# Rounding of the quantised weights in the latent stage, the learned edges in two other stages, and a reordered expert loop, in an eight-core chain of four transformer layers

**Trace summary.** One profiled execution on the slowest core, in us unless ns is written; L12 is line 12 of the kernel. 1 busy time (PEld: TensorE's weight loads), 2 busy tenths in 40 slices (PEclk: granted clock), 3 DMA queues, 4 the chain that ended last, 5 costly groups with the idle time before them and its releaser, 6 DMA issues. The chain is left out here.

```text
span 1355.3 us, 15661 instructions; the slowest of 8 cores (1339.1 to 1355.3 us)
## 1 busy us (share of the span) xinstructions
PE 931.6 (69%) x5224; PEld 461.7 (34%) x5224; DVE 930.0 (69%) x1504; ACT 637.0 (47%) x1225; POOL 435.8 (32%) x376
## 2 busy tenths in 40 slices
PE   2687778883554777758895678888345868467557
PEld 1233343431121222225422244345244633245225
DVE  4557644665985899888876577678597877449530
ACT  2667534653562666644973544343033338534122
POOL 2522111212550455525643312200171059435100
PEclk9678788885777888878997979999766979879769
DMA  6100000102431011138311000000420024233100
GB/s 209 48 0 10 22 0 1 32 24 93 153 127 55 24 32 32 33 104 284 110 32 55 0 16 1 0 1 0 158 90 1 1 81 148 65 122 102 43 9 16
DMA packets 25377, 79.14 MB, mean 58 GB/s; under 512 B 4401, under 2 KB 6066, under 8 KB 20818
## 3 DMA queue, kind: packets, MB, share of 16 engines
q1 hardware_dynamic: 18882, 67.38, 15.3%
q10 hardware_dynamic: 6416, 10.76, 3.1%
HBM read 69.20 MB, written 0.52 MB: 51 GB/s over the span
## 5 line engine op out<-in xcount | busy, mean ns | idle before, releaser
L277 POOL TENSOR_SCALAR ss_below<-ss_unit 128x1024 uint8<-128x1024 f32 x256 | 289.0, 1129 | 540.8 <-PE psum L303 462.5
L300 PE MATMUL psum<-ss_stack,ss_minus 128*64 128x512 f16 x1024 | 242.7, 433 | 155.9 <-ACT ss_error L347 129.2
L383 DVE TENSOR_REDUCE ss_errors<-ss_error 128x16 f32<-128x1024 f32 x256 | 298.9, 1212 | 42.3 <-ACT ss_error L347 37.7
L347 ACT ACTIVATE ss_error<-psum 128x512 f32<-128x512 f32 x512 | 273.4, 609 | 83.9 <-PE psum L303 52.5
L303 PE MATMUL psum<-ss_below,ss_add 128*64 128x512 fp8e4 x1024 | 239.4, 426 | 0.0
L300 PEld LDWEIGHTS psum<-ss_stack,ss_minus 128*64 128x64 f16 x1024 | 71.4, 118 | 315.3 <-issue 249.8
L303 PEld LDWEIGHTS psum<-ss_below,ss_add 128*64 128x64 bf16 x1024 | 74.7, 120 | 32.0 <-issue 19.3
L729 PE MATMUL psum<-gat_probs_t,gat_feat 128*64 128x512 f32 (+1 forms) x128 | 56.0, 592 | 13.8 <-ACT gat_sum_t L813 13.8
L1845 PE MATMUL psum<-ident,qw_w 128*128 128x128 f32 x128 | 27.3, 404 | 46.1 <-DVE qw_w L1767 19.5
L1792 POOL TENSOR_SCALAR qw_clipped<-qw_level 128x2048 bf16<-128x2048 int8 x8 | 21.0, 2628 | 108.7 <-DVE qw_level L1814 108.6
L1714 DVE MAX8 th_top<-th_work 128x8 f32<-128x512 f32 x80 | 54.8, 685 | 0.0
(11 more groups left out here) (422 smaller groups left out, 1898.1 us busy)
## 6 DMA issues: line engine op xcount, KB each, us to landing
ss_w<-in_w_quantised SPq DMA_DIRECT2D x16, 512.0 KB, 4.1
ss_stack<-ss_halves ACTq DMA_DIRECT2D x64, 128.0 KB, 2.7
bf_whole<-in_d_w SPq DMA_DIRECT2D x8, 1024.0 KB, 7.3
qw_w<-in_w_quantised SPq DMA_DIRECT2D x8, 1024.0 KB, 14.2
lw_wq<-in_Wq SPq DMA_DIRECT2D x4, 1024.0 KB, 8.3
out_weights<-in_Wo SPq DMA_DIRECT2D x4, 1024.0 KB, 6.9
s_whole<-in_W0g SPq DMA_DIRECT2D x4, 1024.0 KB, 5.9
s_whole<-in_W1g SPq DMA_DIRECT2D x16, 256.0 KB, 2.7
```

Source lines behind the costliest of these rows:

```text
L277: self.nc.gpsimd.tensor_scalar(self.below[:, n % self.RING, :], self.unit[:, g % self.UNITS, :], -1.0 / (FIRST + s), QMAX, ALU.mult, ALU.a ...
L300: nc.tensor.matmul(acc[half(row), :], self.minus[:], self.stack[:, g % self.UNITS, row, at], start=True, stop=False)
L347: self.nc.scalar.activation(self.error[:, n % self.ERRORS, k * 512:(k + 1) * 512], self.psum[:, self.bank_of[2 * n + k], :], ACT.Square, b ...
L383: nc.vector.tensor_reduce(self.errors[:, g % 2, :, s], self.blocks(self.error[:, n % self.ERRORS, :]), AX.X, ALU.add).then_inc(self.summed, 1)
```

**Old kernel.**

| what | value |
|---|---|
| times of the kernel, three runs | 1361.17, 1408.17 and 1411.0 us (median 1408.17) |
| the profiled execution: its own time | 1357.05 us |
| its span on the slowest core (cores 1339.1 to 1355.3) | 1355.3 us |
| busy: TensorE, VectorE, ScalarE, GpSimd | 931.6 (69%), 930.0 (69%), 637.0 (47%), 435.8 us (32%) |
| mean granted TensorE clock, cores | 0.827 to 0.840 |
| HBM read | 69.20 MB |

**Reference program.**

```python
# layer 0 mixer: two graph-attention layers over 512 nodes, 8 heads (its masked softmax is touched only by a filler)
# layer 1 mixer: latent attention, 16 heads
# layer 1 ffn: both weights are quantised by blocks of 64 (16 scales are tried per block)
base = maximum(amax(abs(wb)), 1e-8) / 15
best_scale = ...                      # the shrink 0.4 .. 1.0 of base with the least squared error
deq = clip(round(wb / best_scale), -15, 15) * best_scale
h = maximum(x @ deq_fc.T, 0);  out = (h * h) @ deq_proj.T
# layer 2 ffn: 8 experts of 192, the best 2 of 8 weighted
out = einsum('eth,te->th', (silu(x @ gate) * (x @ up)) @ down, coeff)
# layer 3 mixer: does not use attention over x, only the context ctx
sim = (ctx @ Wq.T) @ (ctx @ Wk.T).T * const
threshold = top_k(sim, 153)[..., -1]
A = sigmoid(sim) * (sim >= threshold);  A = (A + A.T) * 0.5
x = x + tanh(g) * ((1 - gamma) * norm(x) + gamma * A)
# layer 3 ffn: x + tanh(g) * (gelu(norm(x) @ W0.T + b0) @ W1.T + b1)
```

**Patch.** The last eight rounds of the latent stage now round and clip the weights, as soon as the scale search is done: eight times a DMA of 1 MB, one VectorE product to int8 and two ScalarE Relus to clip. To end the search sooner its filler slots go from three to four a round. The quantised stage only scales those levels (one VectorE instruction a group) and turns them; it uses no GpSimd and no weight DMA, and the projections and similarities of the learned edges are made in it. Sixteen takes of the threshold search move from the experts to the graph-attention stage. In the expert stage the first gate and up products come ahead of the routing, the routing weight is multiplied in four steps later, the down projection runs within the loop, and the edges are masked, turned and added; the split of the last weights has pieces of at most 1024 columns and starts three chunks later. Norm, learned graph and norm become one stage.

```diff
 # latent stage
-        FIRST_SLOTS, ROUND_SLOTS = 4, (1, 2)
+        FIRST_SLOTS, ROUND_SLOTS = 4, (2, 2)
-        def rounds(fill, *halves):
+        def rounds(fill, late, *halves):
             for s in range(-3, H + 3):
...
+                late(s - (H + 3 - search.LEVELS))       # LEVELS = 8
...
+    def load_raw(self, sp, g):                          # SyncE
+        if g == 0:
+            sp.wait_ge(self.summed, self.STEPS)
+        wait(sp, self.rounded, g - 1)
+        sp.dma_start(self.raw[g % 2], self.weights[:, g * 2 * self.GL:(g + 1) * 2 * self.GL]
+                     ).then_inc(self.raw_loaded[g % 2], 16)
+    def round_raw(self, dve, g):                        # VectorE, late(g)
+        dve.wait_ge(self.raw_loaded[g % 2], 16 * (g // 2 + 1))
+        wait(dve, self.lifted, g - 1)
+        nc.vector.tensor_tensor(self.blocks(self.loose[:, g % 2, :]), self.blocks(self.raw[g % 2]),
+                                self.inverse[:, at].unsqueeze(2).broadcast_to([P, 2 * self.GB, BLOCK]),
+                                ALU.mult).then_inc(self.rounded, 1)
+    def clip_levels(self, act, g):                      # ScalarE, late(g - 1)
+        act.wait_ge(self.rounded, g + 1)
+        nc.scalar.activation(self.lift, self.loose[:, g % 2, :], ACT.Relu, bias=QMAX).then_inc(self.lifted, 1)
+        act.wait_ge(self.lifted, g + 1)
+        nc.scalar.activation(self.levels[:, g, :], self.lift, ACT.Relu, scale=-1.0,
+                             bias=2.0 * QMAX).then_inc(self.levelled, 1)
 # quantised stage
-    (SyncE) sp.dma_start(wt[:, g, :], weight[:, g * GL:(g + 1) * GL])      # 8 x 1 MB
-    (GpSimd) clip of each group, scale of groups 2, 4, 6
-    (VectorE) round_levels(g), scale of the other groups, take_low(g)
+    (VectorE) scale(g): scalar_tensor_tensor(wt, levels[g], QMAX, negative scales, ALU.subtract, ALU.mult); take_low(g)
+    (TensorE, ScalarE) edges.project, copy_projections, similarities, copy_similarities
 # graph attention (VectorE): one take a head
-                    rounds(l, ..., ((invert_and_copy, 0), (mask_scores, 1)), ((deep_vector, 0),) if l == 0 else ())
+                    rounds(l, ..., ((invert_and_copy, 0), (mask_scores, 1)),
+                           ((deep_vector, 0), (take, -1)) if l == 0 else ((take, 0),))
 # experts
-    TAKES = 2
+    LAG, AHEAD, RING, SPLIT_FROM = 4, 3, 8, 3
+        def steps(run):
+            for i in range(CH + LAG + AHEAD):
+                run(i, lambda part, k: part(k) if 0 <= k < CH else None)
+                def run(i, at):                          # TensorE
+                    at(gate_and_up, i)                   # routes behind the first
+                    at(weigh, i - LAG)
+                    at(put_out, i - LAG - AHEAD + 1)
+                    if i == TURN_AT: edges.turn(...)
+                def run(i, at):                          # ScalarE
+                    at(silu, i)                          # from k = 3 on it also takes split.act_turn(act, k - 3)
+                    at(copy_coefficients, i - LAG)
+                    at(take_high, i - LAG - 1)
+                    if i == CH: edges.sigmoids(...)
+                def run(i, at):                          # VectorE
+                    at(multiply, i)                      # and one take, was two
+                    at(weigh, i - LAG)
+                    at(take_low, i - LAG - 1)
+                    if i == CH: thresholds.finish(...); edges.own_thresholds(...)
+                    if i == MASK_AT: edges.mask_in(...); edges.coefficients(...); edges.mask_own(...)
+                    if i == ADD_AT: edges.add_turned(...)
-        widest = max(high.shape[2] for _, high, _ in weights)
+        widest = min(widest, max(high.shape[2] for _, high, _ in weights))   # 1024 for W0g and W1g
 # norm, learned graph, norm
-                norm_stage(nc, "n6", x_res, OT, psum, ident, xn=xn)
-                learned_graph_stage(nc, x_res, xn, threshold, share, psum, ident, gates, io)
                 xt16 = buf("xt16", [P, DC, OWN], F16)
-                norm_stage(nc, "n7", x_res, OT, psum, ident, xt16=xt16)
+                learned_graph_stage(nc, x_res, edges, xt16, psum, ident)
 # the new stage: statistics, x * (1 + c * r) - m * c * r, + edges, statistics, normalise, turn, copy
```

More of the change, by code:

```diff
@@ L226, in __init__ @@
         self.summed = st.sem("ss_summed")
+        self.raw_loaded = [st.sem(f"ss_raw_loaded{k}") for k in range(2)]
+        self.rounded = st.sem("ss_rounded")
+        self.lifted = st.sem("ss_lifted")
+        self.levelled = st.sem("ss_levelled")
+        flat = lambda tile: tile[:].rearrange("p a n -> p (a n)")
+        self.raw = (flat(self.wt), flat(self.unit))
+        self.loose = flat(self.below)[:, 0:4 * GL].bitcast(I8).rearrange("p (k n) -> p k n", k=2)
+        self.lift = flat(self.halves).bitcast(BF16)
+        self.levels = flat(self.error)[:, 0:4 * GL].bitcast(I8).rearrange("p (g n) -> p g n", n=2 * GL)
+        self.inverse = self.base
+        self.LEVELS = GROUPS // 2
     def use(self, *banks):
@@ L1474, in _ @@
                 search.rest(search.sp_slot, sp)
+                for g in range(search.LEVELS):
+                    search.load_raw(sp, g)
             @block.gpsimd
@@ L1588, in copy, with clip @@
                                          ACT.Copy).then_inc(copied_a, 1)
+                def clip(g):
+                    if g >= 1:
+                        search.clip_levels(act, g - 1)
                 def copy_lat(h):
@@ L1594, in copy_lat @@
                                          ACT.Copy).then_inc(lat_copied, 1)
-                rounds(lambda k: search.slots(search.act_slot, act, k),
+                rounds(lambda k: search.slots(search.act_slot, act, k), clip,
                        ((lambda h: copy_projection(h, 0), 3), (lambda h: copy_projection(h, 1), 2),
@@ L1737, in quantised_stage @@
+def quantised_stage(nc, search, fc, proj, edges, psum, ident, w):
     GL = 2048
@@ L1743, in quantised_stage @@
     BANKS_USED = 4
-    POOL_SCALED = (2, 4, 6)
+    PROJECT_AT, COMPARE_AT = 2, 4
     with Stage(nc) as st:
[L1746 to L1750, removed]
+        wt = st.sbuf("qw_w", [P, RING, GL])
+        negative = st.sbuf("qw_negative", [P, GROUPS * GB])
+        edge_buffers = edges.buffers(st)
         own = st.sem("qw_own")
[L1752 to L1755, removed]
+        scaled = st.sem("qw_scaled")
         turned = st.sem("qw_turned")
@@ L1782, in _ @@
             def _(sp):
[L1783 to L1796, removed]
+                edges.load(sp, edge_buffers, w)
             @block.scalar
@@ L1844, in _ @@
                             at = (q * 4 + k) * P
-                            last = nc.tensor.transpose(psum[:, n % BANKS_USED, k * P:(k + 1) * P], wt[:, g, at:at + P],
+                            last = nc.tensor.transpose(psum[:, n % BANKS_USED, k * P:(k + 1) * P], wt[:, g % RING, at:at + P],
                                                        ident[:])
                         last.then_inc(turned, 1)
+                    if g + 1 == PROJECT_AT:
+                        edges.project(pe, edge_buffers, psum)
+                    if g + 1 == COMPARE_AT:
+                        edges.similarities(pe, edge_buffers, psum)
 def squared_ffn_stage(nc, x_res, xt, w_in, w_out, thresholds, psum, gates):
@@ L1927, in __init__ @@
             for c in range(high.shape[1]):
-                self.pieces.append((weight[:, c, :], high[:, c, :], low[:, c, :],
-                                    whole[:, len(self.pieces) % self.RING, 0:high.shape[2]]))
+                for at in range(0, high.shape[2], widest):
+                    some = slice(at, min(at + widest, high.shape[2]))
+                    self.pieces.append((weight[:, c, some], high[:, c, some], low[:, c, some],
+                                        whole[:, len(self.pieces) % self.RING, 0:some.stop - some.start]))
     def share(self, turn):
@@ L2279, in _, with experts_stage @@
                 dve.wait_ge(x_ready, 1)
-def experts_stage(nc, x_res, xt, up, gate, down, split_of, thresholds, psum, ident, gates, w):
+def experts_stage(nc, x_res, xt, up, gate, down, split_of, thresholds, edges, share, psum, ident, gates, w):
     E, I = 8, 192
-    TAKES = 2
+    LAG, AHEAD, RING, SPLIT_FROM = 4, 3, 8, 3
     EI = E * I
     CH = EI // P
+    MASK_AT, TURN_AT, ADD_AT = CH + 2, CH + 3, CH + 4
     with Stage(nc) as st:
-        split = split_of(st, CH)
+        split = split_of(st, CH - SPLIT_FROM)
         router = st.sbuf("moe_router", [P, DC, E])
@@ L2340, in _ @@
             def _(pool):
-                for k in range(CH):
+                pool.wait_ge(coeff_ready, 1)
+                for k in range(CH - SPLIT_FROM):
                     split.pool_turn(pool, k)
@@ L2345, in _ @@
             def _(pe):
[L2346 to L2352, removed]
@@ L2367, in _, with gate_and_up @@
-                pe.wait_ge(hidden_ready, CH)
-                for t in range(OT):
```

(125 more changed lines are left out.)

427 lines of the change are left out of this document (239 added, 188 removed).

**Predicted.** Stages run one after another, each piece worth what it shortens its own stage; VectorE was taken to bound the quantised stage. 24 + 33 + 13 - 14 - 6 = 50 us off 1357 gave 1308 us, range 1284 to 1358.

**Outcome.** Run time went down by 2.7%.

| | before | after |
|---|---|---|
| times, four runs each | 1361.17, 1361.65, 1408.17, 1411.0 us | 1322.48, 1323.1, 1326.55, 1326.93 us |
| ratio to before | 1 | 0.9731, 95% interval 0.9695 to 0.9766 |
| the profiled execution's own time | 1357.05 us | 1326.93 us |
| span on the slowest core | 1355.3 us | 1325.1 us |

The change made the kernel 2.7% faster.

The account below looks back on a forecast made before the run.

Parts of the forecast that it names:

- Learned graph, 24 us forecast: Between last expert addition and first Gelu product: 39.9 us falls to an estimated 16 us, 24 us gone, edges made elsewhere.
- Quantised stage and rounding, 33 less 14 us forecast: VectorE-bound quantised stage falls from 78 to about 45 us, 33 us gone; rounding in the last eight latent rounds returns 14.
- Experts, 13 us forecast off: Expert stage loses takes, routing wait and separate down projection; with the split-weights chain ending it, 13 of a possible 30 us.
- Graph attention, 6 us forecast lost: Sixteen takes moved into the graph attention, whose VectorE has slack, cost 6 us.
- The strongest way to the other side: Rounding delays attention 40 us, takes cost 22 us, split holds experts at old length: 57 saved, 62 lost, 1362 us.

**Why the prediction was right in direction and too large in size.**

The kernel became faster mainly for two reasons, each shown by putting its part back alone. The rounding of the quantised weights moved into the latent stage: with it put back the ratio to the old kernel rose from 0.973 to 0.993. The three stages around the learned graph became one, with its edges made elsewhere: with the three stages put back it rose to 0.990. The prediction of 1308 us, 50 us off, was met by 1325 us, about 36 us off, mainly because one term had the wrong sign: between the two profiled executions the four terms below come to 29 us, and 18.6 of the missing 21 us lie in the experts.

- **Learned graph, 24 us forecast, 24.3 us measured** (39.6 to 15.3 us, medians of eight cores). Two norms and an addition without borders were put at 16 us. Making the edges elsewhere was rightly called hidden: with the three stages back and no edge work in the others, the experts were no shorter (104.6 against 102.5 us), nor was the quantised stretch (261.9 against 262.3 us).
- **Quantised stage and rounding, 33 less 14 us forecast, 22 us measured.** The net came out near the forecast because two sizes were both too large. The 78 us of the old stage, from which the 33 us were counted, began at 958 us, but VectorE's last addition of the attention ran to 961.9 us and the first rounding started at 972.0 us; from there to the last low part it was 64 us, and it became 38 us (980.6 to 1018.6 us), 26 us less: without GpSimd beside it VectorE scales eight groups in 18.1 us and takes low parts in 19.6 us. Less was given back than the 14 us. From its first maximum to its last product the attention took 203.1 us before and 200.6 after, rounding included. The denser search slots delay the first maximum by 3.4 us; with the rounding and the old slots put back it came at the old time. Two of the eight roundings stand behind the last addition in VectorE's order, so that rounding and clipping trail it by 10 us; but from that addition to the first work on a group 10.1 us had passed before, and 11.2 us passed after, since no load is waited for any more. The Trainium skill ("SBUF — State Buffer", "Who interferes with whom") says that a VectorE instruction with two inputs in on-chip memory contends with a GpSimd instruction that reads there, since its second input comes through a read port that the two engines share. The traces agree: the same 128x2048 rounding took 2.28 to 5.70 us in the stage with GpSimd's clip, and 2.28 to 2.29 us after, when GpSimd was idle.
- **Experts, 13 us forecast off, 5.6 us measured on: the step that failed.** The prediction said that the chain of split weights, a ring of two buffers, would end the stage, and that it started later and had fewer chunks to run in; it still counted a gain. It did not work out that chain's own length. Each buffer waits for load, high part and low part in series, and the pieces of the first matrix were halved, so the two buffers held half the bytes: from its first piece on ScalarE to the first of the second matrix 29.9 us passed (1181.5 to 1211.4 us), where it had been 19.7 us. So most of the job's growth, 55.4 to 67.3 us, lies there. And ScalarE's fixed order put TensorE's 0.36 us copy behind three such waits. With a third buffer and nothing else the stage took 83.2 instead of 102.5 us and the ratio was 0.960; with the pieces moved behind the short instructions and nothing else it took 95.2 us. With the third buffer the forecast's 13 us were met (96.9 to 83.2 us). How much of the growth over the old kernel is the halved piece, how much the order and how much TensorE's granted clock (in this stage of the profiled cores 0.81 before, 0.76 after, 0.81 with three buffers) was not separated.
- **Graph attention, 6 us forecast lost, 11.4 us between the two profiled executions.** The size was about right; the rest goes with TensorE's granted clock. With the sixteen takes in it, in the changed kernel and four variants of it that leave this stage as it is, the stage ended at 319.1 to 327.2 us; without them, in the old kernel and with the takes put back into the experts, at 315.8 and 318.4 us. Over the cores with a granted TensorE clock of 0.81 or more the median with takes is 321.4 us, against 316.5 us without them: 5 us. That VectorE had slack was true (it stood idle 53.9 us for TensorE's transposes), but TensorE's own wait for VectorE's copies rose from 11.3 to 16.3 us on the profiled cores, and VectorE's order has takes in front of such copies. In the experts the takes' absence won only 5.6 us of their 22 us, for VectorE did not bound that stage.
- **The strongest way to the other side**, rounding that holds up the attention by 40 us, did not come. Its part about the experts, that the split keeps them at their old length, did.

**What to carry to other kernels.**

Where a stage hides a side job in a small ring of buffers, work out that job's own length first (time of one buffer's round over the number of buffers, times the pieces). Reordering the engine that feeds it shortens it only so far, and a third buffer can be worth more: here reordering alone took the job from 67.3 to 61.8 us, a third buffer alone to 49.8 us. In an engine with a fixed order, issue the short instructions that others wait for ahead of anything that may wait for a DMA. Work taken off an engine pays only in the stage that this engine bounds: moved takes cost some 5 us in one stage and gave 5.6 us in the other, while the attention that took in the rounding, with denser search slots before it, was no longer than before (200.6 against 203.1 us).

**What the runs showed of the hardware that was not expected.**

With the takes in the graph attention the same stretch of instructions ran at different granted TensorE clocks on different cores of one execution. The windows 54 to 315 us of the changed kernel, on cores 0 and 4 (columns: busy time and count of each engine, then the granted clock):

```profile
core 0 of [0, 1, 2, 3, 4, 5, 6, 7], span 1325.1 us
core 0: us, PE busy (x) PEld busy (x) DVE busy (x) ACT busy (x) POOL busy (x), PEclk, DMA share, GB/s
54.00:315.00 261.00, 209.79 (x861) 93.83 (x858) 169.88 (x339) 146.21 (x306) 46.30 (x43) 0.76 0.05 13
...
core 4 of [0, 1, 2, 3, 4, 5, 6, 7], span 1308.4 us
core 4: us, PE busy (x) PEld busy (x) DVE busy (x) ACT busy (x) POOL busy (x), PEclk, DMA share, GB/s
54.00:315.00 261.00, 198.16 (x868) 90.84 (x868) 175.75 (x356) 145.82 (x307) 46.28 (x42) 0.82 0.05 13
```

At 0.76 the next stage began at 329.9 us, at 0.82 at 320.3 us. In the 40 traces with the takes there, a core had between 0.76 and 0.83; in the 16 without them all had 0.80 to 0.82. The 25 cores with the takes at 0.81 or more ended the stage at a median of 321.4 us, the 14 at 0.79 or less at 326.5 us. So by these medians about half of the 11.4 us goes with the clock and not with the takes' own time. The Trainium skill ("TensorE: Matmul & The Clock Gate", "What's actually happening") says that the clock is low by default and that TensorE's activity releases it. What decides which mean clock a core is granted is not shown: core 4, at 0.82, ran the same stream as core 0, at 0.76, and its TensorE waited no less for VectorE's copies (18.4 against 16.3 us).
